# The first attention of a five-layer transformer kernel in another order, with part of the next MoE layer moved into it

## The chip, the cores and the metric

The kernel runs on all 8 cores of one Trainium2 chip. The time is that of the slowest core, in microseconds of the device. Each core has TensorE (PE, matmuls), VectorE (DVE), ScalarE (ACT), GpSimd (POOL) and SyncE (SP, which issues the DMAs), each with a queue of its own that it works off in order; they wait for one another through semaphores. A matmul writes PSUM, 8 banks of 128 partitions by 512 f32.

## What is computed

Two sequences of 1024 tokens, 128 features. Six residual layers, each behind a layer norm:

```python
x = x + 0.5 * L0_ffn(layernorm(x))     # dense MoE, 8 experts, top 2 gates
x = x + L0_attn(layernorm(x))          # 16 heads of 8, causal
x = x + 0.5 * L0_ffn(layernorm(x))     # the same weights again
x = x + 0.5 * L1_ffn(layernorm(x))     # mixture of two experts, perturbed weights
x = x + L1_attn(layernorm(x))          # 16 heads of 64, causal
x = x + 0.5 * L1_ffn(layernorm(x))
# L0_ffn: gates = sigmoid(u @ centroids.T), top 2 kept and normed
#   h = gelu(u @ W1[e] + b1[e]); out = sum_e gates[e] * (h @ W2[e] + b2[e])
# L0_attn: softmax(Q K^T / sqrt(8), causal) V, then WO
```

The change touches the second layer (the first attention) and the head of the third (the second run of the MoE).

## The kernel before, in words

Four cores share a sequence. Each of them computes the first four layers for all 1024 tokens by itself, as 8 tiles of 128 tokens or two halves (chunks) of 512; there is no exchange between cores.

**The first attention** (`attn0_...`, lines 969 to 1208) takes the heads in 4 groups of 4 and the queries in 2 halves: 8 sets, first the four of half 0, then the four of half 1. Its order on three engines is written out in strings (lines 66 to 84); each letter is a step and its number in the order is counted. On TensorE: `p` and `u` projections to Q, K and V; `m` scores for the row maxima (80), which VectorE reduces (line 1166); `r` a transpose of the maxima of a set (12), which ScalarE copies (line 1105) and SyncE moves by DMA into a row of Q (line 940); `s` the scores (80, line 983), which wait for that row, and on which ScalarE takes the exponential (line 1123); `v` the products with V (72 parts, line 1033), in bank 6 for half 0 and bank 7 for half 1; `t` four transposes of a set's sums (8, line 1046), which VectorE divides (`d`, lines 1186 and 1187); `f` transposes of a half's heads (line 1053); `o` the output projection of a half. `x` is the transposing of the second half of the attention's own input. The digit behind `m`, `r`, `s` and `t` is one of three PSUM slots of two banks; a step waits until the reader of the slot's last content is done. On ScalarE `e` is the exponential, `o` the copy of a set's sums, `z` the f16 copy behind `f` (line 1129); on VectorE `x` is a maxima reduction, `d` the division, `l` the low part behind `z` (line 1194), `a` the residual addition (line 1199), `n` the statistics of half 0 for the next norm. GpSimd masks the diagonals.

**The MoE layer** then norms all 8 tiles on VectorE (`norm_vector`, line 315: statistics, their aggregation, nine small steps for 1/sqrt, then `u` tile by tile, line 340), while TensorE runs 22 matmuls whose result nobody reads (`keep_warm`, line 403). TensorE transposes `u` with such fillers between (`transpose_tensor`, line 408); ScalarE copies each half to `uT` and `uH` (lines 428 and 429) and VectorE writes `uL` (line 436); 16 gate matmuls (line 780) and ScalarE's exponential (line 787) follow. Then 32 units run, 4 for each expert, a unit being 128 of the 512 hidden features: `hidden` makes three f16 products a half into PSUM banks 0 to 3 (lines 297 to 299), ScalarE the gelu (line 639), `outputs` multiplies with W2 into banks 6 and 7 (line 599, f32). For the odd units of the first six experts ScalarE and GpSimd split the hidden features into two f16 parts first (lines 526 and 517), and `outputs` uses the three-product form. VectorE adds an expert's result to `x`, weighted by its gate (line 675); the outputs of the next expert's first unit wait for this. Gate values are worked out on VectorE (lines 795 to 822), ahead of everything else of the units.

Between the units runs the search for the fifth layer's thresholds: VectorE and ScalarE count (lines 1307 and 1270), and a small matmul on TensorE adds the counts up (line 1349). In this run of the MoE these matmuls stand in TensorE's queue at units 1, 3, 4, 6, 7 and so on; each waits for its counts, and the next counts wait for its result. The one at unit 3 stands ahead of the hidden products of unit 5 and the outputs of unit 3.

## Time and profile before

| | us |
|---|---|
| three runs | 542.34, 535.41, 541.15 |
| their median | 541.15 |
| the profiled execution | 535.23 |
| its span, slowest core (core 2) | 533.5 |
| spans of the 8 cores | 521.9 to 533.5 |

The profile is of one more execution; its span runs from the first to the last instruction of the slowest core. Engines over this span: TensorE 484.1 us busy (91%), VectorE 358.4 (67%), ScalarE 331.6 (62%), GpSimd 187.4 (35%). A busy TensorE isn't TensorE at its peak: the granted clock stands beside it (1.00 is 2.4 GHz, 0.50 is 1.2 GHz). The first attention's maxima run from about 130 to 249 us, its end is at 271, the second MoE run ends at about 385.

### The profile page before, as it was taken

How to read it: one execution, taken by the hardware profiler on the slowest of the kernel's cores; microseconds unless marked ns; L12 is line 12 of the kernel's file. 1: busy time of each engine (PE TensorE's matmuls, PEld its weight loads, DVE VectorE, ACT ScalarE, POOL GpSimd, SP SyncE). 2: the span in 40 equal slices, each digit the busy share in tenths (PEclk: the TensorE clock that was granted, in tenths of full speed). 3: DMA queues.
4: the chain of work that ended last, by engine and by line, in shares of the span. 5: the costliest groups of instructions: out<-in, count | busy, mean ns of one | idle time of the engine just before them, and what ended most of it. 6: DMA issues, size and time to landing. Idle time of an engine off the chain costs nothing.

```text
span 533.5 us, 11308 instructions; the slowest of 8 cores (521.9 to 533.5 us)
## 1 busy us (share of the span) xinstructions
PE 484.1 (91%) x4430; PEld 307.5 (58%) x4430; DVE 358.4 (67%) x990; ACT 331.6 (62%) x506; POOL 187.4 (35%) x239
## 2 busy tenths in 40 slices
PE   7989999889899989998999999899999977689876
PEld 3657867675343322333557777678767734466745
DVE  5845677577878875886188679562564677778663
ACT  3757768644577874886539877773165045838825
POOL 4465554800124211212103333349723126447400
PEclk9989999999989975999799999999999998979998
DMA  7722231211000000000000111100040022201000
GB/s 179 200 94 80 80 112 47 80 41 40 2 2 3 1 2 0 2 3 2 1 1 2 41 41 41 40 2 11 11 100 0 1 60 60 60 19 44 2 2 10
DMA packets 12246, 20.27 MB, mean 38 GB/s; under 512 B 3225, under 2 KB 6690, under 8 KB 12066
## 3 DMA queue, kind: packets, MB, share of 16 engines
q1 hardware_dynamic: 12194, 19.55, 13.2%
q8 instruction: 35, 0.57, 0.5%
q14 instruction: 17, 0.14, 0.1%
HBM read 12.04 MB, written 4.33 MB: 31 GB/s over the span
## 4 chain that ended last, share of the span: by engine, by line
PE 63%; DVE 18%; ACT 6%; SPq 4%; issue 4%; DMA 3%; POOL 1%; DVEq 0%; ACTq 0%
PE psum L599 14%; PE psum L297 8%; PE psum L299 7%; PE psum L298 7%; PE psum L1033 6%; PE psum L983 3%; PE psum L1007 3%; DVE mx L1905 3%; DVE mx L1166 3%; ACT arena L1123 2%; DMA arena<-mrow 2%; DVE x L675 2%; DMA arena<-in_W 2%; PE psum L1013 1%; DVE miss L1307 1%
## 5 line engine op out<-in xcount | busy, mean ns | idle before, releaser
L639 ACT ACTIVATE arena<-psum,b 128x1024 f32<-128x1024 f32 (+1 forms) x80 | 82.6, 1040 | 35.9 <-PE psum L299 35.3
L1166 DVE TENSOR_REDUCE mx<-psum 128x8 f32<-128x1024 f32 (+1 forms) x80 | 87.6, 1115 | 25.7 <-PE psum L1007 19.9
L517 POOL TENSOR_TENSOR arena<-arena 128x512 f16<-128x512 f32 x48 | 54.6, 1158 | 97.7 <-ACT arena L526 97.7
L1123 ACT ACTIVATE arena<-psum 128x1024 f32<-128x1024 f32 (+1 forms) x80 | 72.6, 937 | 25.3 <-PE psum L983 24.7
L599 PE MATMUL psum<-ws,arena 128*128 128x128 f32 x640 | 79.2, 278 | 4.0 <-DVE x L675 4.0
L599 PEld LDWEIGHTS psum<-ws,arena 128*128 128x128 f32 x640 | 76.1, 192 | 8.8 <-issue 5.9
L1149 POOL TENSOR_SCALAR_AFFINE_SELECT arena<-arena 128x256 f32<-128x256 f32 x64 | 25.1, 406 | 101.8 <-ACT arena L1123 101.6
L675 DVE SCALAR_TENSOR_TENSOR x<-psum,gw,x 128x128 f32<-128x128 f32 x144 | 39.2, 342 | 30.8 <-PE psum L599 21.4
L297 PE MATMUL psum<-uH,ws 128*128 128x512 f16 x128 | 49.0, 383 | 0.5 <-ACT arena L639 0.5
L298 PE MATMUL psum<-uH,ws 128*128 128x512 f16 x128 | 48.9, 382 | 0.0
L299 PE MATMUL psum<-uL,ws 128*128 128x512 f16 x128 | 48.8, 381 | 0.0
L1033 PE MATMUL psum<-arena 128*32 128x256 f32 (+1 forms) x640 | 45.5, 400 | 0.2 <-ACT arena L1112 0.2
L297 PE MATMUL psum<-ws,arena 128*128 128x128 f16 x192 | 34.0, 221 | 2.6 <-POOL arena L517 2.6
L405 PE MATMUL psum<-identb 128*128 128x512 bf16 x137 | 32.8, 394 | 3.0 <-POOL maskt L2099 3.0
L983 PE MATMUL psum<-arena 32*128 32x512 f16 (+3 forms) x192 | 31.0, 360 | 4.5 <-DMA arena<-mrow 3.6
L1810 ACT ACTIVATE arena<-psum 128x512 f32<-128x512 f32 x36 | 21.7, 602 | 20.8 <-PE psum L1629 20.6
L299 PE MATMUL psum<-ws,arena 128*128 128x128 f16 x192 | 34.0, 221 | 0.0
L298 PE MATMUL psum<-ws,arena 128*128 128x128 f16 x192 | 34.0, 221 | 0.0
L1270 ACT ACTIVATE miss<-m2a,edge 128x512 f16<-128x512 uint16 x32 | 22.7, 712 | 14.0 <-DVE edge L1305 14.0
L1283 DVE TENSOR_TENSOR below<-psum,rank 128x4 f32<-128x4 f32 x31 | 5.0, 161 | 39.0 <-PE psum L1349 38.9
L1007 PE MATMUL psum<-arena 32*128 32x128 f16 (+2 forms) x320 | 29.2, 276 | 2.0 <-DVE mx L1166 1.2
L1270 ACT ACTIVATE miss<-key_in,edge 128x512 f16<-128x512 uint16 x32 | 22.7, 711 | 11.2 <-DVE edge L1305 11.1
(325 smaller groups left out, 1097.0 us busy)
## 6 DMA issues: line engine op xcount, KB each, us to landing
kept<-ws SPq DMA_DIRECT2D x8, 512.0 KB, 2.9
ws<-kept SPq DMA_DIRECT2D x8, 512.0 KB, 3.3
arena<-arena SPq DMA_DIRECT2D x24, 128.0 KB, 2.3
arena<-in_W SPq DMA_DIRECT2D x6, 384.0 KB, 6.7
arena<-in_PJ SPq DMA_DIRECT2D x2, 512.0 KB, 6.0
ws<-in_W SPq DMA_DIRECT2D x6, 128.0 KB, 6.7
x<-in_x SPq DMA_DIRECT2D x2, 256.0 KB, 4.0
arena<-in_W SPq DMA_DIRECT2D x2, 256.0 KB, 3.6
```

The source lines that it names most:

```text
L297: pe.matmul(out, lH, rH, start=start, stop=False, skip_group_check=skip)
L298: pe.matmul(out, lL, rH, start=False, stop=False, skip_group_check=skip)
L299: return pe.matmul(out, lH, rL, start=False, stop=stop, skip_group_check=skip)
L517: nc.gpsimd.tensor_tensor(fL[:, i % 2, r], fh[:, n % HB, r], fH[:, i % 2, r], ALU.subtract).then_inc(f.lo, 1)
L599: m = nc.tensor.matmul(b[:, t * D:(t + 1) * D], fh[:, n % HB, r], wo[:, w], start=first, stop=past, skip_group_check=True)
L639: nc.scalar.activation(dst, pre, func, bias=bias).then_inc(f.act, 1)
L675: m = nc.vector.scalar_tensor_tensor(out=xs[:, tt, :], in0=out_bank(e, c, tk)[:, t * D:(t + 1) * D], scalar=gw[:, e, tt:tt + 1], in1=xs[:, ...
L983: m = nc.tensor.matmul(o_[:, at:at + w_], k0[r, g, kt * P:(kt + 1) * P], q0[r, g, q:q + w_], start=True, stop=True)
L1033: m = nc.tensor.matmul(bank[6 + c][32 * j:32 * j + 32, q - c * CH:q - c * CH + w_], v0[:, kt, HG * g + j, :], probs_of(s, j // 2, h)[:, j ...
L1123: nc.scalar.activation(probs_of(s, hp, h)[:, :, 0:w_], slot0("s", v).rearrange("p (j n) -> p j n", j=2)[:, :, 0:w_], ACT.Exp, scale=float( ...
L1166: nc.vector.reduce_max(places[:, hp, :, at:at + (nb - 1) * step + 1:step], o_.rearrange("p (j s n) -> p j s n", j=2, n=P)[:, :, 0:nb, :], ...
L1270: nc.scalar.activation(miss[:, j, :].bitcast(F16), keys(r, j), ACT.Sign, scale=-1.0, bias=edge[:, part:part + 1], accum_out=cnt[:, j:j + 1 ...
```

## The change

The three strings are another order. In the new ones the steps of half 0 behind its sums (`t`, `d`, `f`, `z`, `l`, `o`, `a`) stand among those of half 1. New letters: `N` on VectorE norms half 0 whole, `X` transposes it on TensorE and splits it on ScalarE (bank 6), `M` writes its `uL`. `H` (TensorE), `G` (ScalarE, with the f16 copy for odd units) and `Y` (TensorE) are the hidden products, gelu and outputs of the units 0 to 3 of the second MoE run for half 0 only (`EARLY` = 4). The MoE run itself then norms, transposes and splits only half 1 (bank 7, 17 warm matmuls instead of 22), and its units 0 to 3 compute half 1 only; from unit 4 on nothing differs. ScalarE loads the Exp table ahead of that half's split. Semaphore counts take the four early units into account (`outputs_past`). Up to the last maximum, TensorE's string holds 69 `s`, 59 `v` and no `t` before, and 70 `s`, 56 `v`, 6 `t` and 1 `f` after.

```diff
@@ -64,23 +64,23 @@
 PE_ORDER0 = (
...
-    "v s2 m0 s1 s2 v v m0 r1 v m2 m1 s0 v v v m0 s2 v v s1 m2 s0 v v m1 m2 s0 s1 r2 t0 s1 t2 s0 s1 s2 t0 "
-    "v s1 s0 s2 v v v v s1 s0 v v v v v v v v t2 t1 t0 t2 t1 f f o o "
+    "m0 v v m2 m1 m0 s2 f v r1 s2 s1 m0 v v s2 v m0 s1 v s2 m1 s0 v s2 m1 v v s0 m2 m1 v s2 o r0 s1 v v "
+    "s2 s0 s1 t2 v v s0 s1 v v v v s2 s0 s1 X v v v v v v v H t2 H f H Y o Y H Y Y "
 ).split()
 ACT_ORDER0 = (
...
-    "e e e e e e r e e e o e e e e e r e e e e o e e r e e e e e e e e e o z z "
+    "e e e e e e o r e e e e e z r e e e e e e e e e r e o e e e e e e e e X o G G z G G "
 ).split()
 DVE_ORDER0 = (
...
-    "x x x x x x x x x x x x x x x x x x x x x x x x x x x x x x x d d d d d d d d l l a n a "
+    "x x x x L x x x x x x x x x x x x x x x x x x x x x d x x x x x x x d x x x x x x d x x x x x x x d "
+    "x x x x x x x x x x x x x x d x x x x x x x x x d x x x x x x l x x x x x x a N d M d l a "
 ).split()
@@ -372,13 +371,23 @@
+        def second_half_vector(dve, n, src, dst, seen):
+
+            dve.wait_ge(*seen)
+            link(dve, norm_half(dve, src, 1))
+            for t in range(TPC, T):
+                nc.vector.tensor_scalar(dst[:, t, :], src[:, t, :], mv[:, t, 0:1], nrm[:, 1, t:t + 1],
+                                        ALU.subtract, ALU.mult).then_inc(n.u, 1)
...
-        def transpose_half(pe, n, src, half, warm=0):
+        def transpose_half(pe, n, src, half, warm=0, place=None):
+
+            b = bank[half if place is None else place]
...
@@ -508,22 +517,37 @@
             pool.wait_ge(split.hi2, e + 1)
             nc.gpsimd.tensor_tensor(lo, wf[:, e % 2, DFF:WCUT], hi, ALU.subtract).then_inc(split.lo2, 1)
 
-        def halve_unit(pool, f, n):
+        def outputs_past(n, early):
+
+            return early + n + 1 if n < early else NCH * (n + 1)
+
+        def halve_unit(pool, f, n, early=0, first=False):
 
             i = HALVED.index(n)
-            pool.wait_ge(f.hi, i + 1)
-            for c in range(NCH):
+            pool.wait_ge(f.hi, (0 if first else early // 2) + i + 1)
+            for c in (0,) if first else (1,) if n < early else range(NCH):
                 r = EVERY.columns(c)
                 nc.gpsimd.tensor_tensor(fL[:, i % 2, r], fh[:, n % HB, r], fH[:, i % 2, r],
                                         ALU.subtract).then_inc(f.lo, 1)
 
-        def halve_scalar(act, f, n):
+        def halve_scalar(act, f, n, early=0, first=False):
 
             i = HALVED.index(n)
-            act.wait_ge(f.act, n + 1)
+            act.wait_ge(f.act, (0 if first else early) + n + 1)
             if i >= 2:
-                act.wait_ge(f.y, NCH * (HALVED[i - 2] + 1))
-            nc.scalar.activation(fH[:, i % 2, :], fh[:, n % HB, :], ACT.Copy).then_inc(f.hi, 1)
+                act.wait_ge(f.y, outputs_past(HALVED[i - 2], early))
+            r = EVERY.columns(0) if first else EVERY.columns(1) if n < early else slice(0, TOK)
+            nc.scalar.activation(fH[:, i % 2, r], fh[:, n % HB, r], ACT.Copy).then_inc(f.hi, 1)
+
+        def early_unit_scalar(act, f, n):
+
+            act.wait_ge(f.h1, n + 1)
+            if n >= HB:
+                act.wait_ge(f.y, n - HB + 1)
+            nc.scalar.activation(fh[:, n % HB, EVERY.columns(0)], hidden_bank(n, EVERY)[:, 0, :], ACT.Gelu,
+                                 bias=b1_0[:, n:n + 1]).then_inc(f.act, 1)
+            if n in HALVED:
+                halve_scalar(act, f, n, first=True)
 
         def ffn_gpsimd(pool):
 
...
@@ -559,18 +583,19 @@
-                    pe.wait_ge(f.act, n - 1)
+                    pe.wait_ge(f.act, (0 if first else early) + n - 1)
                 w = slice(q * P, (q + 1) * P)
-                for c in range(tk.chunks):
+                for c in (0,) if first else (1,) if n < early else range(tk.chunks):
                     if n == 0:
...
@@ -580,11 +605,12 @@
-                        pe.wait_ge(f.lo, NCH * HALVED.index(n) + c + 1)
+                        i = HALVED.index(n)
+                        pe.wait_ge(f.lo, early // 2 * c + i + 1 if n < early else NCH * i + c + 1)
                         if c == 0:
                             pe.wait_ge(split.lo2, e + 1)
-                    elif c == 0:
-                        pe.wait_ge(f.act, n + 1)
+                    elif c == chunks[0]:
...
@@ -624,21 +656,23 @@
-                    act.wait_ge(f.y, tk.chunks * (n - HB + 1))
-                act.wait_ge(f.h1, n + 1)
+                    act.wait_ge(f.y, outputs_past(n - HB, early) if early else tk.chunks * (n - HB + 1))
+                act.wait_ge(f.h1, early + n + 1)
                 bias = b1[:, n:n + 1]
                 pre = hidden_bank(n, tk)
                 dst = fh[:, n % HB, 0:tk.tiles * P].rearrange("p (c n) -> p c n", c=tk.chunks)
+                if n < early:
+                    pre, dst = pre[:, 1:, :], dst[:, 1:, :]
...
@@ -1066,7 +1109,30 @@
+            def next_tokens(_):
+                transpose_half(pe, moe[1].n, u, 0, place=6)
...
+            m = moe[1]
+            hidden, outputs = ffn_products(pe, m.f, E0, m.n, moe_weights, units_ready(1), EARLY)
+
+            def first_hidden(i):
+                if i == 0:
+                    pe.wait_ge(n.exp, ITEMS)
+                    pe.wait_ge(n.mxd, len(FILL_LIST))
+                    pe.wait_ge(n.rowd, len(ROWS0))
+                    pe.wait_ge(n.div, NS0 - 1)
+                hidden(i, True)
+
+            def first_outputs(i):
+                outputs(i, first=True)
...
@@ -1130,7 +1196,13 @@
-            steps = {"x": late_tokens, "h": high, "p": parts, "w": keep_v, "r": rows, "e": probs, "o": keep_sums, "z": results}
+            def next_tokens(_):
+                split_half_scalar(act, moe[1].n, 0, True, place=6)
+
+            def first_unit(i):
+                early_unit_scalar(act, moe[1].f, i)
+
+            steps = {"G": first_unit, "X": next_tokens, "x": late_tokens, "h": high, "p": parts, "w": keep_v, "r": rows, "e": probs, "o": keep_sums, "z": results}
             for kind, i in numbered(ACT_ORDER0):
                 steps[kind](i)
 
@@ -1200,10 +1272,13 @@
-            def early(_):
-                norm_early(dve, moe[1].n, x, (n.x, 1))
-
-            steps = {"L": late_tokens, "x": maxima, "d": divide, "l": low, "a": add, "n": early}
+            def next_norm(_):
+                first_half_vector(dve, moe[1].n, x, u, (n.x, 1))
+
+            def next_low(_):
+                split_half_vector(dve, moe[1].n, 0, place=6)
+
+            steps = {"L": late_tokens, "x": maxima, "d": divide, "l": low, "a": add, "N": next_norm, "M": next_low}
             for kind, i in numbered(DVE_ORDER0):
                 steps[kind](i)
 
@@ -2120,8 +2195,10 @@
 
             pool.wait_ge(*done[1])
             attn0_gpsimd(pool, tn0)
+            for n_ in HALVED[0:EARLY // 2]:
+                halve_unit(pool, moe[1].f, n_, first=True)
             for n_ in HALVED:
-                halve_unit(pool, moe[1].f, n_)
+                halve_unit(pool, moe[1].f, n_, EARLY)
             ffn_gpsimd(pool)
             attn1_weights_gpsimd(pool, tn1, (mix[0].n2.u, mix[0].n2.u0 + T))
             pool.wait_ge(*done[4])
@@ -2135,10 +2212,13 @@
             pe.wait_ge(const.maskb, 4)
             for k in (0, 1):
                 m = moe[k]
-                transpose_tensor(pe, m.n, u, (22, 22)[k], True)
+                if k == 0:
+                    transpose_tensor(pe, m.n, u, 22, True)
+                else:
+                    transpose_half(pe, m.n, u, 1, 17, place=7)
                 moe_gate_tensor(pe, m.n, m.g)
                 ffn_tensor(pe, m.f, E0, m.n, moe_weights, bias_tensor(pe, m.f, m.g, E0, EVERY, b2_0), search_tensor(pe, k),
-                           ready=lambda e: (loaded(k, e), (split.lo, e + 1 if k == 0 else E0)))
+                           ready=units_ready(k), early=k * EARLY)
                 if k == 0:
                     transpose_half(pe, norm["a0"], u, 0, 15)
                     pe.wait_ge(const.l0, 4)
@@ -2161,10 +2241,13 @@
                 m = moe[k]
                 if k == 0:
                     first_halves_scalar(act)
-                split_scalar(act, m.n, True)
+                    split_scalar(act, m.n, True)
+                else:
+                    nc.scalar.activation(table[:, :], ident[:, 0:1], ACT.Exp)
+                    split_half_scalar(act, m.n, 1, True, place=7)
                 moe_gate_scalar(act, m.g)
                 ffn_scalar(act, m.f, E0, EVERY, ACT.Gelu, b1_0, bias_scalar(act, m.f, E0, EVERY),
-                           search=search_scalar(act, k))
+                           search=search_scalar(act, k), early=k * EARLY)
                 if k == 0:
                     split_half_scalar(act, norm["a0"], 0, False)
                     attn0_scalar(act, tn0)
@@ -2191,9 +2274,10 @@
                 if k == 0:
                     norm_early(dve, m.n, x, (load.x, 16))
                     norm_vector(dve, m.n, x, u, (load.x2, 16), TPC)
+                    split_vector(dve, m.n)
                 else:
-                    norm_vector(dve, m.n, x, u, done[2], TPC)
-                split_vector(dve, m.n)
+                    second_half_vector(dve, m.n, x, u, done[2])
+                    split_half_vector(dve, m.n, 1, place=7)
 
                 def tops():
                     moe_gate_tops(dve, m.g)
```

## Rows read from the trace of the kernel before

**Rows 1.** List of cores: span, mean granted clock.
```profile
core 0: 521.9 us, clock 0.976
...
core 2: 533.5 us, clock 0.957
```
**Rows 2.** The maxima (line 1166) by source, core 0, then core 2.
```profile
L1166 DVE TENSOR_REDUCE mx<-psum x80: 680/1223/1227, 129.2 to 236.9; 128x8 f32<-128x1024 f32 x64, 128x4 f32<-128x512 f32 x16
...
L1166 DVE TENSOR_REDUCE mx<-psum x80: 680/1223/1227, 133.6 to 247.9; 128x8 f32<-128x1024 f32 x64, 128x4 f32<-128x512 f32 x16
```
**Rows 3.** Windows, core 2: length, busy us by engine, granted clock, DMA.
```profile
195.00:211.00 16.00, 15.99 (x110) 4.20 (x109) 7.48 (x9) 8.34 (x9) 1.58 (x4) 0.50 0.00 1
248.40:252.70 4.30, 1.96 (x17) 1.12 (x15) 2.08 (x6) 3.50 (x5) 1.22 (x4) 0.96 0.00 0
253.00:258.00 5.00, 5.00 (x30) 1.60 (x30) 0.55 (x2) 3.44 (x4) 0.01 (x1) 0.50 0.00 0
```
**Rows 4.** Window of the maxima on core 0, same columns.
```profile
129.00:237.00 108.00, 100.58 (x1139) 38.30 (x1138) 89.44 (x92) 85.02 (x118) 24.44 (x60) 0.98 0.01 2
```
**Rows 5.** Groups by line and form, 124 to 270: busy us, mean ns.
```profile
L1046 PE MATMUL psum<-ident,arena 128*128 128x128 f32 x32 | 4.9, 299 | 0.0
...
L1187 DVE TENSOR_TENSOR z<-psum,r 128x128 f32<-128x128 f32 x8 | 2.3, 291 | 0.3
...
L1186 DVE RECIPROCAL r<-psum 128x16 f32<-128x16 f32 x8 | 2.0, 251 | 13.6 <-PE psum L1046 13.6
```
**Rows 6.** Timeline, core 2, last maximum and next scores: start, us, instructions.
```profile
247.93 1.23 DVE L1166 TENSOR_REDUCE mx<-psum 128x8 f32<-128x1024 f32 x1 [0.20 <-PE psum L1013]
...
252.76 1.03 PE L983 MATMUL psum<-arena 32*128 32x512 f16 x4 [1.26 <-DMA arena<-mrow]
```
**Rows 7.** Timeline, the attention's end.
```profile
260.42 3.67 PE L1033 MATMUL psum<-arena 128*32 128x256 f32 x72
...
264.16 0.60 ACT L1112 ACTIVATE arena<-psum 128x512 f32<-128x512 f32 x1 [2.16 <-PE psum L1033]
...
267.99 0.60 ACT L1129 ACTIVATE arena<-psum 128x512 f16<-128x512 f32 x1 [0.37 <-PE psum L1053]
...
270.05 4.91 PE L405 MATMUL psum<-identb 128*128 128x512 bf16 x22
```
**Rows 8.** Timeline, norm and split of the MoE run, the Gelu table.
```profile
271.51 0.87 DVE L320 BATCH_NORM_STATS2 bn<-x 128x6 f32<-128x128 f32 x4
...
274.90 2.15 DVE L340 TENSOR_SCALAR u<-x,mv,nrm 128x128 f32<-128x128 f32 x8
...
278.59 0.69 DVE L436 TENSOR_TENSOR uL<-psum,uH 128x512 f16<-128x512 f32 x1 [0.33 <-ACT uH L429]
...
279.46 1.28 ACT L630 ACT_TABLE_LOAD   x1
...
280.75 0.20 ACT L630 ACTIVATE table<-ident 128x1 f32<-128x1 f32 x1
```
**Rows 9.** Timeline, units 0 to 4 of the MoE run.
```profile
284.13 2.27 POOL L517 TENSOR_TENSOR arena<-arena 128x512 f16<-128x512 f32 x2 [21.43 <-ACT arena L526]
...
285.41 1.08 DVE L816 TENSOR_TENSOR ga<-ga 128x64 f32<-128x64 f32 x1
...
286.54 0.22 PE L297 MATMUL psum<-ws,arena 128*128 128x128 f16 x1
...
287.74 0.28 DVE L822 TENSOR_TENSOR gw<-ga,gs 128x64 f32<-128x64 f32 x1
...
287.87 0.38 PE L297 MATMUL psum<-uH,ws 128*128 128x512 f16 x1
...
289.17 1.95 PE L599 MATMUL psum<-ws,arena 128*128 128x128 f32 x16
...
290.95 0.28 PE L1349 MATMUL psum<-cnt,ones 128*128 128x4 f32 x2
...
295.16 2.03 PE L599 MATMUL psum<-ws,arena 128*128 128x128 f32 x16
```

More of the change, by code:

```diff
@@ L546, in build, with ffn_products, hidden @@
         AHEAD_UNITS = 2
-        def ffn_tensor(pe, f, ne, n_, weights, bias, search=None, gate=(), ready=None):
+        def ffn_products(pe, f, ne, n_, weights, ready, early=0):
             tk = n_.tk
-            def hidden(n):
+            def hidden(n, first=False):
                 e, q = divmod(n, FC)
@@ L601, in outputs, with ffn_tensor @@
                     m.then_inc(f.y, 1)
+            return hidden, outputs
+        def ffn_tensor(pe, f, ne, n_, weights, bias, search=None, gate=(), ready=None, early=0):
+            tk = n_.tk
+            hidden, outputs = ffn_products(pe, f, ne, n_, weights, ready, early)
             units = ne * FC
```

44 lines of the change are left out of this document (28 added, 16 removed), and 16 rows, old and new, of tables (ACT_ORDER0, PE_ORDER0).

## The prediction

> **What bounds the kernel now.** Read the list of cores first: it says how much the cores of one execution differ. Core 2, the slowest, spans 533.5 us at a mean granted clock of 0.957, core 0 521.9 us at 0.976 [rows 1]. The row of the 80 maxima (line 1166), asked on both, shows where 6.6 us of this lie: from the first reduction's start to the last one's, core 0 needs 236.9 − 129.2 = 107.7 us, core 2 247.9 − 133.6 = 114.3 us [rows 2]. The windows name the cause: from 195 to 211 core 2 ran at 0.50, TensorE's 1.2 GHz level, with TensorE always busy and VectorE busy for 7.5 of 16 us. It falls once more ahead of the last scores: TensorE was busy for 1.96 of the 4.3 us from 248.4, and stood at 0.50 behind them [rows 3].
>
> At full clock no engine is full. On core 0 VectorE is busy for 89.4 and ScalarE for 85.0 of 108 us [rows 4]: three PSUM slots that each wait for a fill, a semaphore and a reader. I call 107.7 us the body.
>
> Then the timeline from the end of the attention on. The last products with V end at 260.42 + 3.67 = 264.09; call this V [rows 7]. The MoE layer can run freely once `uL` of the second half is there, at 278.59 + 0.69 = 279.28; call this U, V + 15.2 [rows 8]. Outputs of unit 4 begin at 295.16, U + 15.9 [rows 9]. The change works on these three stretches; behind them the code is the same.
>
> **Body.** Six of the eight token transposes (`t`) with their divisions (`d`), the first `f` and the first `l` move ahead of the last maximum; the counts of m, r, p and u don't change. A `d` is 0.25 + 0.29 us on VectorE, a `t` four matmuls of 0.30 us in flight, 0.6 us in all [rows 5]. Put wholly on VectorE they add 6 × 0.54 + 0.69 (`l`, as long as the like subtraction in [rows 8]) = 3.9 us to 89.4. In slots each `t` holds one of three for about 0.6 + 0.54 + 0.1 us, so 6 × 1.24 / 3 = 2.5 us. In the 18.6 us in which VectorE idles they could cost nothing. What the other interleaving of the strings is worth no row shows: the least is no cost at all, the most the full 3.9. I take 2.5, as the idle time is slot latency and the `t` take slots.
>
> **From the last maximum to V.** Now: the last reduction starts at 247.93, the first score that needs its row starts at 252.76 after a DMA wait [rows 6], V is at 264.09. Afterwards two scores and two parts of products with V fill the DMA wait where a `t`, a score, a `t` and a score did, and ahead of the row stands the first `o`. A part is 8 records, 3.67 us / 72 × 8 = 0.41 us [rows 7], a `t` 0.6: the filling is worth 0.4 us less. Seven scores of hp 1 and 13 parts follow as before, and the new `X` (four transposes, 0.5 us) joins them. `N`, the norm of half 0, takes about 5 us of VectorE (below) after the last maximum; the next thing behind it, `d` 6, is due for the fifth of the seven scores, some 8 us after that maximum: in time by 2 us. I take 0. The bounds: 5 us at 0.50 [rows 3] would be some 2.8 us shorter at full clock if the new filling keeps it (ScalarE's seven exponentials then bind), and half a microsecond longer if `H` 0 waits for `M`.
>
> **V to U.** Now the chain is: `o`-copy 0.6 from 264.16, five `t`, divisions, `f`, ScalarE's `z` to 268.59 (V + 4.5), `l`, `o`, and 22 warm matmuls from 270.05 (V + 6.0) [rows 7]. Afterwards only one half is left, but ScalarE has `G G` ahead of the last `z`. Copy until V + 0.7; `H` 0 (three matmuls of 512 columns, 0.64 us; half of the 1.30 us between 287.87 and 289.17 [rows 9]) until V + 0.8; table load 1.28 [rows 8] until V + 2.2; two gelus of 512 columns and the halving copy, each taken at the 0.60 of a 512-column copy [rows 7]; `z` runs V + 4.05 to V + 4.65, now V + 3.9 to V + 4.5. So the end of the last `o` stays, V + 6.2. Behind it TensorE has Y1, H3, Y2, Y3 (0.67 and 0.9 us a half: 1.33 / 2 from the two starts 286.54 and 287.87, 1.8 / 2 from the 16 matmuls of [rows 9]). Y2 ends at V + 8.3. Y3 is a halved unit: gelu of H3 to V + 8.2, copy to V + 8.9, GpSimd's subtraction 2.27 / 2 = 1.13 us [rows 9] to V + 10.1. So Y3 runs V + 10.15 to V + 10.85, after 1.8 idle us. Only then come the 17 warm matmuls, 4.91 / 22 = 0.22 us each: 3.7 us, to V + 14.5. Four transposes with three fillers 0.9, `uT` and `uH` 0.6 each, `uL` 0.69 give U at V + 17.4, against V + 15.2 now: **+2.2 us**. VectorE would be ready much earlier: add 0.7, statistics 0.87, then the 2.5 us that now lie between 272.38 and 274.90, less 0.3 for four tiles fewer, then four tiles of 0.27 [rows 8]: last tile V + 11.2. If that chain set U, it would be V + 13.4, 1.8 us earlier than now: the lower bound. If the warm matmuls ran at half clock, 3.7 us more: the upper. The way past TensorE's queue decides; I take its sum.
>
> Two more table loads (to Exp and back) stand in ScalarE's idle time ahead of the transposes and under VectorE's first count: no cost.
>
> The table load in the rows costs just itself: it starts at 279.46, takes 1.28 us, and ScalarE's next activation starts at 280.75, 0.01 us behind its end [rows 8]. The Trainium skill ("ScalarE: Activation LUTs", What ACT_TABLE_LOAD costs) states 1283 ns for the load and some 1380 ns of drain besides, 2.66 us for a switch. That speaks against a `G` ahead of `z`: by the page U would be another 1.4 us later and the time 543.4. By the rows it doesn't arise, and I go by the rows.
>
> **U to the outputs of unit 4.** TensorE is rid of half of four units: half of 4 × 1.30 + 2 × 1.33 + 2 × 1.9 us is 5.8 us [rows 9]. But what lets it go on there is not TensorE. VectorE's gate weights end at 288.02 (U + 8.7), then it takes the first search total and counts the next, and TensorE's total at 290.95 (U + 11.7) waits for that count; it stands in TensorE's queue ahead of the hidden products of unit 5 and the outputs of unit 3. The halved work ahead of it, gate matmuls included, would be done by about U + 9 and then wait for 2.5 us. Saved are only what is behind the total, half of unit 3's outputs, 0.67 us, and some 0.4 of the 1.08 us that the gate's multiplication takes under GpSimd's two subtractions [rows 9], of which one is left: **−1.1 us**. Bounds: −5.8, if nothing but TensorE bound, and 0.
>
> **Sum.** 2.5 + 0 + 2.2 − 1.1 = +3.6 us. The profiled execution took 535.23 us, its span 533.5 and 1.7 around it; so 538.8 by its own time. It is the lowest of four known (535.23, 535.41, 541.15, 542.34; mean 538.5), and the shown median is 5.9 above it. As a median moves with how the low clock falls, I add the sum to the mean of the four: **542 us**, no change that a measurement of about 2% (11 us) can tell.
>
> **Rivals.**
> A, paid in full: the work moved is worth its 5.8 us, and U is set by VectorE's chain. For it: from 286.54 on TensorE's products follow one another in [rows 9] with no gap but the total's. Against: the place of the total in the queue. −5.8 − 1.8 + 2.5 = −5.1: 533.4 us.
> B, the low clock comes into the head of the MoE layer: one stretch at 1.2 GHz that starts in the waits at Y3 and behind the outputs of unit 2. It decides from where TensorE's rows there stand at 0.50. The stretch of 16 us in [rows 3] would make 8 us of TensorE's work take 16 where TensorE bounds: 542.1 + 8 = 550 us, slower than before. For it: two idle times of 1.8 and 2.5 us that are not there now. Against: 4.3 us with 1.96 busy came before the fall in [rows 3], and warm matmuls stand between the two.
> C, the other order keeps the clock up in the attention: −2.8 at its end and −2.5 to −6.6 in its body (cores differ by up to 6.6 [rows 2]). About 535 us, with A 529. For it: `t`, `f` and `o` now fill waits. Against: the same DMA wait with hardly more under it.
> D, it doesn't do what it says, as the search and the gate hold the layer to its old times in full and the body pays 3.9: 2.5 more than forecast, 545 us, inside my range.
>
> The Trainium skill ("TensorE: Matmul & The Clock Gate", Part 1) has the gate pass half or all of the clock pulses by TensorE's activity, 1.2 or 2.4 GHz; both levels stand in [rows 3], and that is what B and C hang on.
>
> **Numbers.** Forecast with D 0.50 (its own range 537 to 547), A 0.22, B 0.16, C 0.12. The range for 8 in 10: 530 to 551. Below 530 lie the part of C that joins A and the best of A; above 551 a longer stretch than B's. Faster by over 2% (under 530.3): 0.13; slower by over 2% (over 552): 0.14; within: 0.73.
>
> **What would show it.** Last minus first maximum on core 0: 110 us, not 107.7. `z` 1 at about 4 us after V, right behind two gelus and a copy, with a gap of no more than 0.1 us around the table load. TensorE idle for over 1 us ahead of Y3, and 17 warm matmuls that end later than VectorE's last `u` tile by some 3 us. U at V + 17.4. TensorE waiting for over 2 us for the second search total, outputs of unit 4 at U + 14.8. Wrong would be: `u` later than the warm matmuls; outputs of unit 4 before U + 12; a body shorter than 107 us on every core.

## The result and the profile after

| | before | after | forecast |
|---|---|---|---|
| median us, 12 runs each | 539.99 | 539.31 | 542.0 |
| ratio of the comparison, 95% interval | | 1.006 [1.0033, 1.0087] | 1.007 |
| the profiled execution, us | 535.23 | 539.29 | 538.8 |
| body, least and median core | 107.6, 110.2 | 113.2, 114.8 | +2.5 |
| last maximum's start to V, median core | 16.2 | 14.6 | 0 |
| V to U, every core | 15.2 | 17.1 | +2.2 |
| U to the outputs of unit 4, every core but core 7 | 15.9 | 15.0 | −1.1 |
| first maximum to the outputs of unit 4, median core | 157.5 | 161.6 | +3.6 |

The time lies inside "no change that 2% can tell", and the interval shows a small loss, some 3.2 us. The medians of all runs hardly differ, as single disturbed executions weigh in them; the ratio leaves these out, and the profiled executions (4.1 us apart) and the last row (4.1) agree with it in size. V, U and the body are those of the prediction.

The list of cores after, against [rows 1]: core 3 is now the slowest, and the quickest core has moved up by 8.6 us, from 521.9 to 530.5.

```profile
core 0: 530.5 us, clock 0.970
...
core 3: 537.2 us, clock 0.954
```

The row of the 80 maxima on core 3, against [rows 2], and windows over the same stretch on the core with the shortest and one with the longest body, against [rows 4] (columns: window, its length, busy time and count of PE, PEld, DVE, ACT and POOL, granted clock, DMA share, GB/s):

```profile
L1238 DVE TENSOR_REDUCE mx<-psum x80: 681/1223/1227, 130.5 to 248.1; 128x8 f32<-128x1024 f32 x64, 128x4 f32<-128x512 f32 x16
```

```profile
129.10:242.30 113.20, 104.22 (x1136) 40.29 (x1138) 92.58 (x105) 86.03 (x119) 24.26 (x59) 0.97 0.01 2
```

```profile
130.50:248.10 117.60, 108.91 (x1136) 40.88 (x1138) 92.74 (x104) 86.32 (x119) 24.14 (x59) 0.91 0.01 2
```

VectorE is busy for 92.6 to 92.7 us where it was 89.4. The six `d` and the `l` are 3.9 us by themselves; their records overlap their neighbours' by the rest. VectorE's idle time hasn't shrunk to take it in; it is 20.6 us on core 4, which had 18.3 before (the halves of that body stand below). The clock column gives the time at the lower level, since 1 − clock is half of that share: on core 3 it was 2 × 0.09 × 117.6 = 21 us, on core 4 7 us. In the mean over all cores it is some 14 us after and 11 before. TensorE is busy for 104.2 of the 113.2 us on core 4.

Where the body's loss lies is seen on core 4, of before first and then of after, each body cut at the start of the 59th maximum; two windows of 8 us stand behind them:

```profile
129.40:207.90 78.50, 72.14 (x783) 27.65 (x784) 65.36 (x68) 62.08 (x90) 19.56 (x47) 0.98 0.01 2
207.90:237.00 29.10, 28.09 (x359) 10.54 (x359) 23.98 (x25) 22.77 (x28) 4.75 (x12) 1.00 0.01 2
```

```profile
129.10:209.30 80.20, 73.75 (x796) 28.90 (x795) 66.93 (x76) 62.87 (x91) 19.60 (x47) 0.98 0.01 2
209.30:242.30 33.00, 30.47 (x341) 11.38 (x344) 25.65 (x30) 23.16 (x29) 4.66 (x12) 0.95 0.01 2
161.10:169.10 8.00, 7.95 (x76) 2.78 (x74) 5.27 (x7) 5.43 (x8) 1.59 (x4) 0.79 0.00 0
225.10:233.10 8.00, 6.79 (x60) 2.48 (x58) 5.89 (x7) 3.52 (x5) 1.13 (x3) 0.79 0.01 2
```

Three quarters of the maxima cost 1.7 us more, the last quarter 3.9 us more: there VectorE has 1.7 us more work and 2.2 us more idle time, and one of the two low stretches (0.79 over 8 us) falls in it. The waits view of that last part (total us, times, longest), before and after, has VectorE's largest wait, for the first line of score matmuls, grow from 3.1 to 6.5 us:

```profile
DVE mx L1166 <- PE psum L1007: 3.1, 8, 0.5
```

```profile
DVE mx L1238 <- PE psum L1050: 6.5, 11, 1.5
```

The timeline of core 3 from the end of the body to U, against [rows 6 to 8]:

```profile
248.12 1.23 DVE L1238 TENSOR_REDUCE mx<-psum 128x8 f32<-128x1024 f32 x1 [0.16 <-PE psum L1056]
...
252.66 0.61 PE L1026 MATMUL psum<-arena 32*128 32x512 f16 x4 [1.10 <-DMA arena<-mrow]
...
261.21 1.51 PE L1076 MATMUL psum<-arena 128*32 128x256 f32 x32 [0.20 <-POOL arena L1221]
...
262.77 0.60 ACT L1178 ACTIVATE arena<-psum 128x512 f32<-128x512 f32 x1 [1.07 <-PE psum L1076]
...
263.39 1.28 ACT L547 ACT_TABLE_LOAD   x1
...
264.68 1.26 ACT L547 ACTIVATE arena<-psum,b 128x512 f32<-128x512 f32 x2
...
266.52 0.58 ACT L1195 ACTIVATE arena<-psum 128x512 f16<-128x512 f32 x1
...
268.76 0.69 DVE L1271 TENSOR_TENSOR x<-x,psum 128x512 f32<-128x512 f32 x1 [0.94 <-PE psum L298]
...
271.50 1.15 POOL L530 TENSOR_TENSOR arena<-arena 128x512 f16<-128x512 f32 x1 [3.65 <-ACT arena L540]
...
271.60 1.07 DVE L359 SCALAR_TENSOR_TENSOR nrm<-nrm 128x4 f32<-128x4 f32 x1
...
272.71 0.23 PE L296 MATMUL psum<-ws,arena 128*128 128x128 f16 x1 [1.78 <-POOL arena L530]
...
273.39 3.83 PE L414 MATMUL psum<-identb 128*128 128x512 bf16 x17
...
273.49 1.11 DVE L379 TENSOR_SCALAR u<-x,mv,nrm 128x128 f32<-128x128 f32 x4
...
277.06 0.27 PE L390 MATMUL psum<-ident,u 128*128 128x128 f32 x1
...
279.14 0.69 DVE L410 TENSOR_TENSOR uL<-psum,uH 128x512 f16<-128x512 f32 x1 [4.54 <-ACT uH L404]
```

V is 261.21 + 1.51 = 262.72, 14.6 us behind the last maximum. ScalarE's `z` starts at V + 3.8. TensorE waits 1.78 us at Y3 for GpSimd. VectorE's last `u` tile ends at 274.60, V + 11.9, and the 17 fillers hold the first transpose back till 277.06, V + 14.3. U is 279.83, V + 17.1.

The head of the MoE layer on the same core, against [rows 9]:

```profile
287.47 1.24 DVE L856 TENSOR_TENSOR gw<-ga,gs 128x64 f32<-128x64 f32 x1
...
291.21 0.36 PE L1424 MATMUL psum<-cnt,ones 128*128 128x4 f32 x2 [2.30 <-ACT miss L1345]
...
294.87 2.10 PE L625 MATMUL psum<-ws,arena 128*128 128x128 f32 x16
```

TensorE waits 2.30 us for the second search total at U + 11.4, and unit 4's outputs start at U + 15.0. The halved units have bought idle time there, as the place of the total in the queue let one expect.

Core 7 took 16.7 us. Its timeline, and the window around it, show the clock at 0.50 right behind that same wait: hidden products of 0.59 to 0.63 us instead of 0.38, for some 3.4 us.

```profile
288.37 0.35 PE L1424 MATMUL psum<-cnt,ones 128*128 128x4 f32 x2 [2.29 <-ACT miss L1345]
288.58 0.59 PE L296 MATMUL psum<-uH,ws 128*128 128x512 f16 x1
...
289.81 0.63 PE L296 MATMUL psum<-uH,ws 128*128 128x512 f16 x1
```

```profile
285.00:295.00 10.00, 7.71 (x49) 5.25 (x48) 8.11 (x28) 7.32 (x12) 2.06 (x3) 0.83 0.17 53
```

### The profile page after: what moved, and what is told of

It is laid out like the page before. It is cut to its first block, busy times and chain, and to the rows that moved or that the text cites. A ratio compares the mean times of both kernels' runs of the same rounds, so it can differ in the third digit from the quotient of the medians.

```text
span 537.2 us, 11320 instructions; the slowest of 8 cores (530.5 to 537.2 us)
## 1 busy us (share of the span) xinstructions
PE 485.3 (90%) x4425; PEld 310.4 (58%) x4425; DVE 360.7 (67%) x999; ACT 335.5 (62%) x515; POOL 187.4 (35%) x239
## 4 chain that ended last, share of the span: by engine, by line
PE 63%; DVE 16%; ACT 7%; DMA 4%; issue 4%; SPq 4%; POOL 1%; ACTq 0%; DVEq 0%
PE psum L625 15%; PE psum L296 8%; PE psum L297 7%; PE psum L298 7%; PE psum L1076 5%; PE psum L1026 3%; PE psum L1050 3%; DMA arena<-mrow 3%; DVE mx L1238 3%; PE psum L414 3%; DVE mx L1980 2%; ACT arena L1189 2%; DVE miss L1382 2%; DMA arena<-in_W 1%; DVE x L709 1%
## 5 line engine op out<-in xcount | busy, mean ns | idle before, releaser
L673 ACT ACTIVATE arena<-psum,b 128x1024 f32<-128x1024 f32 (+2 forms) x80 | 80.8, 1019 | 31.5 <-PE psum L298 31.0
L625 PE MATMUL psum<-ws,arena 128*128 128x128 f32 x640 | 81.2, 281 | 4.0 <-DVE x L709 4.0
L625 PEld LDWEIGHTS psum<-ws,arena 128*128 128x128 f32 x640 | 78.2, 195 | 9.1 <-issue 5.9
L1026 PE MATMUL psum<-arena 32*128 32x512 f16 (+3 forms) x192 | 29.6, 349 | 6.9 <-DMA arena<-mrow 5.0
L296 PE MATMUL psum<-ws,arena 128*128 128x128 f16 x192 | 33.6, 219 | 2.1 <-POOL arena L530 2.1
L298 PE MATMUL psum<-ws,arena 128*128 128x128 f16 x192 | 33.5, 219 | 0.0
L297 PE MATMUL psum<-ws,arena 128*128 128x128 f16 x192 | 33.5, 219 | 0.0
```

Source lines behind the costliest of these rows:

```text
L296: pe.matmul(out, lH, rH, start=start, stop=False, skip_group_check=skip)
L297: pe.matmul(out, lL, rH, start=False, stop=False, skip_group_check=skip)
L298: return pe.matmul(out, lH, rL, start=False, stop=stop, skip_group_check=skip)
L625: m = nc.tensor.matmul(b[:, t * D:(t + 1) * D], fh[:, n % HB, r], wo[:, w], start=first, stop=past, skip_group_check=True)
L673: nc.scalar.activation(dst, pre, func, bias=bias).then_inc(f.act, 1)
L1026: m = nc.tensor.matmul(o_[:, at:at + w_], k0[r, g, kt * P:(kt + 1) * P], q0[r, g, q:q + w_], start=True, stop=True)
```

## The experiments

Four kernels went first. The theory was the prediction's own ledger; the rivals were named beside each.

**Fewer warm matmuls.** 17 fillers ahead of the second half's transposes become 3:

```diff
-                    transpose_half(pe, m.n, u, 1, 17, place=7)
+                    transpose_half(pe, m.n, u, 1, 3, place=7)
```

> The changed kernel with 3 warm matmuls instead of 17 ahead of the second half's transposes. Theory (TensorE's queue sets the start of the MoE run: the 17 warm matmuls end 2.5 us after VectorE's last u tile): from the last product with V to the second half's uL 14.5 us instead of 17.1, all cores alike, the rest unchanged, so 2.6 us less in all (ratio to the kernel before about 1.001 instead of 1.006). Rival (the warm matmuls keep the clock up): the granted clock stands at 0.50 somewhere in the 20 us behind, and the gain is under 1 us or a loss.

Measured: V to U 14.1 us on every core, 3.0 less than in the changed kernel; U to unit 4 stays 15.0; 534.63 us (4 runs), ratio to before 0.9884 [0.9714, 1.0054]. Timeline of its core 6:

```profile
259.42 1.51 PE L1076 MATMUL psum<-arena 128*32 128x256 f32 x32 [0.20 <-POOL arena L1221]
...
271.60 0.81 PE L414 MATMUL psum<-identb 128*128 128x512 bf16 x3
...
271.70 1.11 DVE L379 TENSOR_SCALAR u<-x,mv,nrm 128x128 f32<-128x128 f32 x4
...
274.36 0.69 DVE L410 TENSOR_TENSOR uL<-psum,uH 128x512 f16<-128x512 f32 x1 [1.54 <-ACT uH L404]
```

The fillers end before VectorE's tiles do (272.41 against 272.81), so VectorE's chain sets U. From V on, through the tail and the head, the clock stayed at 1.00 on every core: here the fillers cost 3 us and bought nothing. The ratio's interval is wide; that the path was TensorE's queue is shown by the stage alone.

**H3 ahead of `o`.** TensorE's tail `… H Y o Y H Y Y` becomes `… H Y H o Y Y Y`, so that the split of unit 3 starts earlier; the 17 fillers stay:

```diff
-... v v v v v v v H t2 H f H Y o Y H Y Y
+... v v v v v v v H t2 H f H Y H o Y Y Y
```

> The changed kernel with the hidden products of unit 3 ahead of the last output projection (H f H Y H o Y Y Y instead of H f H Y o Y H Y Y). Theory: TensorE's 2 us idle ahead of Y3 comes from the chain H3, gelu, f16 copy, GpSimd's subtraction; started 2 us earlier it is over in time, the idle goes from 2.0 us to under 0.3, and the second half's uL comes at 15.3 us behind the last product with V instead of 17.1. Rival (H3 delays the last o, whose addition sets the chain on VectorE): the addition ends 0.6 us later and uL gains under 1 us.

Measured: V to U 15.2 us on core 3, as expected, but 15.2 to 16.4 over the cores; 538.47 us (10 runs), ratio 1.006 [1.0008, 1.0112], the same as the changed kernel's. The profiled execution is one of 576.62 us, in which the cores' mean clocks lie between 0.836 and 0.893. From V to U core 3 had 0.95, core 6, with the 16.4, had 0.82: the longer values are clock. The wait at Y3 goes, and on core 3 the stage is 1.9 us shorter; that this reaches the kernel's time isn't seen in this run.

**The new interleaving without the moved steps.** The kernel before with the new places of m, s, v, p, u and r; every `t`, `d`, `f`, `z`, `l`, `o` behind the last maximum; no early units. Two places, against the string of the changed kernel:

```diff
-... m2 m1 t2 s0 v v s1 m2 s0 v v m1 r2 ... m0 s2 f v r1 s2 ...
+... m2 m1 s0 v v s1 m2 s0 v v m1 r2 ... m0 s2 v r1 s2 ...
```

> The kernel before with the new interleaving of m, s, v, p, u and r on all three engines, but all t, d, f, l and o behind the last maximum as before, and no early units. Body is the time from the first to the last maximum's start. Theory (the six t with their d are what lengthens the body): 107.6 us on cores with little low clock, as before. Rival (the other interleaving of m, s and v costs by itself): 110 us or more on every core. As six t were bounded at 3.9 us and the body grew by 5.6 us on the cores with the least low clock, I expect something between, 109 us.

Measured: a miss by 8 us and more. Bodies of 117.2 to 126.4 us where some 109 was expected; 543.6 us (8 runs), ratio 1.0117 [1.006, 1.0174]. VectorE's work is back at 89.4 us, but TensorE stood at 1.2 GHz for 23 to 51 us of each body, 33 in the mean, against some 11 before and 14 after. Two cores can be set side by side, this one's core 1 (117.2 us, 23 us low) and the changed kernel's core 3 (117.6 us, 21 us low): at nearly the same clock the body without the `t` is hardly shorter. The rival, that the interleaving costs by itself, said 110 us or more on every core, and it holds as a number; with so much more low clock the whole bodies don't show how much of it is interleaving. Their last quarters do (below).

**No early units.** Half 0 is still finished inside the attention, but units 0 to 3 run whole afterwards:

```diff
-        EARLY = FC
+        EARLY = 0
-... v v H t2 H f H Y o Y H Y Y
+... v v t2 f o
```

> The changed kernel without the early units: no H, G, Y, EARLY = 0, all else as changed, so half 0 is still normed, transposed and split inside the attention. Theory (the early units cost about as much as they give): the last z comes 1 us earlier, the chain to uL 12.5 to 13.5 us instead of 17.1, from uL to the outputs of unit 4 15.9 us instead of 15.0, in sum 2.7 to 3.7 us less than the changed kernel. Rival (the moved products pay): at least 1 us more than the changed kernel.

Measured: V to U 12.8, U to unit 4 16.7, together 29.5 us; the changed kernel has 32.1, the one before 31.1. 535.93 us (10 runs), ratio 0.9991 [0.9946, 1.0035]. Without the four early units these stages are 2.6 us shorter than with them, about what the theory expected (2.7 to 3.7). Beside the first experiment (14.1 + 15.0 = 29.1) it gives their worth once the fillers are right: 0.4 us. With H3 moved as well (13.2 + 15.0, further below) it is 1.3 us, on cores that keep the clock.

The second four asked whether the body's loss comes from the strings, and whether the search total can be moved.

**The old order with the moved steps put in.** The interleaving of before, six `t` and `d`, the first `f`, `z` and `l` inserted by hand where their inputs are ready, the changed tail, 3 fillers; one of the places, against the string of before:

```diff
-... s2 u m1 s0 m2 s1 v s0 m2 s1 v v m0 r2 ...
+... s2 u m1 t0 s0 m2 s1 v s0 m2 s1 v v m0 r2 ...
```

> The changed kernel with the interleaving of p, u, m, r, s and v of the kernel before, into which six t with their d, the first f, z and l are put (three scores behind the copy that each waits for), the changed kernel's tail from the last maximum on, and 3 warm matmuls. Theory after the body-only run (the other interleaving costs about 3 us, the t about 1 us): body 108.5 to 109.5 us on cores with under 5 us of low clock, where the changed kernel has 111.5 and the kernel before 107.6. Rival (six more slot uses cost what they hold of slots and VectorE): 110.5 us or more.

Measured: bodies of 121.6 to 136.4 us, 558.78 us (4 runs), ratio 1.0376 [1.027, 1.0482]. This is the largest miss of the study: no core comes near the theory's 109.5, and the rival's "110.5 us or more" is passed by 11 us on the best core, more than its cause can give. The time at 1.2 GHz is 31 us in the mean of the cores. The clock isn't all of it: core 6, with 14 us of it, takes 121.6 us, a core of the changed kernel with as much (core 1) 114.8. The stretch up to V is longer too, 16.7 to 17.5 us. The waits view of core 6 names one reason, scores that take the slot of a `t` and wait for its division (weight loads first, then matmuls):

```profile
PEld psum L1026 <- DVE z L1259: 8.3, 6, 1.9
...
PE psum L1026 <- DVE z L1259: 6.9, 6, 1.6
```

So the moved steps and the interleaving don't add up: the new order is one in which the `t` fit, the old one isn't.

**A later search.** With 3 fillers, the search's first total, and with it all that follow, comes three units later in TensorE's queue:

```diff
-        FIRST_TOTAL = (4, 1)
+        FIRST_TOTAL = (4, 4)
```

> The changed kernel with 3 warm matmuls and the search of this MoE run begun three units later (totals at units 4, 6, 7, 9, 10 instead of 1, 3, 4, 6, 7). Theory (the second search total in TensorE's queue is what keeps the early units from paying): from uL to the outputs of unit 4 10.0 to 11.0 us instead of 15.0, set by the gate weights and one combine on VectorE; that is 4 to 5 us less than with 3 warm matmuls alone, if the later end of the search costs nothing behind. Rival (gate weights and ScalarE hold it anyway): over 13.5 us.

Measured: U to unit 4 11.8 us, 3.2 less than with the total in its old place (10 to 11 was expected). So the total was what held the halved units. But the kernel took 542.44 us (4 runs), ratio 1.0113 [1.0042, 1.0183]. Its two edits give 3.0 and 3.2 us in these stages, and it is 3.1 us slower than the changed kernel by the medians: some 9 us are given back. In the profiled executions the time from unit 4's outputs to the end is 251.6 us on the median core, with 3 fillers alone it was 241.1. At 375 to 385 GpSimd's work behind the search now lies beside VectorE's norm for the fourth layer. One group of VectorE's, by form, in the window 370 to 395 of core 0, with the early search (the kernel with 3 fillers) and then with the late one (busy us, mean ns | idle before):

```profile
L339 DVE TENSOR_SCALAR u<-x,mv,nrm 128x128 f32<-128x128 f32 x8 | 2.8, 424 | 0.0
```

```profile
L339 DVE TENSOR_SCALAR u<-x,mv,nrm 128x128 f32<-128x128 f32 x8 | 6.9, 936 | 0.0
```

This group is 4.1 us of the loss; where the rest arises wasn't followed up.

**The same search in the kernel before**:

> The kernel before with the search of the second MoE run begun three units later, nothing else. Theory: here TensorE has the whole units 0 to 3 and is nearly full, so from uL to the outputs of unit 4 15.0 to 15.5 us instead of 15.9, under 1 us of gain, ratio 0.998 to 1.0. Rival (the search held this kernel as well): 13 us or less and a ratio of 0.995 or lower.

Measured: U to unit 4 15.6 us instead of 15.9, a gain under 1 us as expected: with whole units TensorE itself takes this time, and the total cost next to nothing. The expected ratio (0.998 to 1.0) was missed: 546.36 us (4 runs), ratio 1.0165 [1.0088, 1.0242], with a like loss behind (248.4 us from unit 4's outputs to the end, 238.4 before).

**All three together**, the old order with `t`, H3 ahead of `o`, 3 fillers, the late search:

> The old interleaving with the t put in, 3 warm matmuls, the hidden products of unit 3 ahead of the last output projection, and the later search, all in one. If the gains add up against the changed kernel (body -2.5, warm -3.0, H3 -1.5 or less as the norm's chain then binds, search -4.5): 11 us less than the changed kernel, some 8 us less than the kernel before, ratio 0.985. If low clock or the search's later end takes it back: 0.995 or above.

Measured: V to U 13.2, U to unit 4 11.8, as their parts say; bodies of 124 to 129 us and the loss behind the search; 561.35 us (6 runs), ratio 1.0295 [1.0199, 1.0392]. The two edits that had failed alone outweigh the two that worked.

What worked was then put on the changed kernel by itself.

**3 fillers and H3 ahead of `o`:**

> The changed kernel with 3 warm matmuls and the hidden products of unit 3 ahead of the last output projection. From the last product with V to uL 13.2 us, as in the combined kernel, to the outputs of unit 4 15.0 more; 3.9 us less than the changed kernel on every core. If that reaches the time, the ratio to the kernel before is 0.999; if low clock eats it, 1.005 or more.

Measured: V to U 13.2 on every core; 534.61 us (13 runs) beside 537.91 of before (29 runs), ratio 0.9972 [0.9942, 1.0001]. Timeline of core 0:

```profile
261.00 1.51 PE L1076 MATMUL psum<-arena 128*32 128x256 f32 x32 [0.20 <-POOL arena L1221]
...
270.93 0.81 PE L414 MATMUL psum<-identb 128*128 128x512 bf16 x3
...
272.78 0.33 PE L390 MATMUL psum<-ident,u 128*128 128x128 f32 x1 [1.03 <-DVE u L379]
...
275.03 0.69 DVE L410 TENSOR_TENSOR uL<-psum,uH 128x512 f16<-128x512 f32 x1 [1.54 <-ACT uH L404]
```

TensorE now waits 1.03 us for VectorE ahead of the first transpose. U is 275.72, V + 13.2: the lower bound that the prediction gave for VectorE's chain was 13.4. U to unit 4 is 15.0 on four cores and 16.5 to 16.7 on the other four, where the clock falls behind the second total as on core 7 above. No kernel of the study has a lower median, and its interval still touches no change.

**Totals closer together.** On top of that, totals 2 to 4 at units 4, 5 and 6:

```diff
+            return places if call == 0 else [places[0], (4, 1), (5, 1), (6, 1)] + places[4:]
```

> As the kernel with 3 warm matmuls and H3 first, but with the second, third and fourth search total of this MoE run at units 4, 5 and 6 (were 3, 4, 6); from the fifth on nothing moves, so the search ends where it did. Theory: from uL to the outputs of unit 4 12.0 to 12.8 us instead of 15.0, nothing lost behind, ratio 0.995. Rival (four totals in four units bind VectorE and ScalarE): the time is given back by unit 8, ratio as without the move.

Measured: U to unit 4 13.7 us, 1.3 less (12.0 to 12.8 was expected), but 535.97 us (12 runs), ratio 0.9971 [0.9929, 1.0013], the same as without: the waits at the totals come back at the next units, as the rival had it. The change of the search doesn't pay here.

**Two ways into the body**, both on the changed kernel. First the `t` of sets 4 and 5 into bank 6, which is idle then, so that they take no slot:

```diff
-                pe.wait_ge(*freed0(n, "t", s))
+                if s not in (4, 5):
+                    pe.wait_ge(*freed0(n, "t", s))
...
-                    m = nc.tensor.transpose(slot0("t", s)[:, i * P:(i + 1) * P], ...
+                    m = nc.tensor.transpose((bank[6] if s in (4, 5) else slot0("t", s))[:, i * P:(i + 1) * P], ...
```

> The changed kernel, but the transposes of the sets 4 and 5 write bank 6, which is idle then, instead of one of the three slots (the first f waits for their divisions). Theory (a t costs the slot that it holds): body 0.8 us shorter than the changed kernel at equal low clock, so 110.8 us on cores with 4.5 us of low clock where the changed orders have 111.6. Rival (a t costs TensorE's and VectorE's place in the queue, not the slot): no difference over 0.3 us.

Then the divisions of sets 0 to 5 cut to their reciprocal, with the multiplication left out:

```diff
+                if s < 6:
+                    nc.vector.reciprocal(r0[:, ts, hs], strips[:, :, :, DH0]).then_inc(n.div, 1)
+                    return
```

> The changed kernel without the multiplication by the reciprocal in the divisions of sets 0 to 5 (the reciprocal stays; z0 is cleared once before the attention, so the heads of these sets come out as zero). VectorE has 6 x 0.33 = 2.0 us less ahead of the last maximum. Theory (VectorE's queue: what is added to it ahead of the last maximum lengthens the body one for one, as 3.3 us more of its work went with 3.8 us of body at equal low clock): 109.6 us on cores with 4.5 us of low clock and 111.1 on those with 6.8, where the changed orders have 111.5 and 113.0. Rival (the other interleaving costs the time): under 0.5 us less.

Measured: ratios 1.004 [1.0011, 1.007] and 1.0075 [1.0033, 1.0118], 538.98 and 539.11 us (10 runs each), and at the same clock the same body. These are the windows of the body on a core of each (first the `t` in bank 6, then the short division), both with 7 us at the lower clock, as core 4 of the changed kernel with 113.2:

```profile
130.50:243.50 113.00, 104.21 (x1136) 40.33 (x1138) 92.63 (x105) 86.05 (x119) 24.26 (x59) 0.97 0.01 2
```

```profile
131.40:244.40 113.00, 103.97 (x1136) 40.02 (x1138) 90.84 (x98) 86.02 (x119) 24.22 (x59) 0.97 0.01 2
```

In the second VectorE has 1.7 us less work, and the body is as long as before. Neither slots nor VectorE's queue is where the `t` and `d` are paid.

## Why the prediction was nearly right, and where it was not

**Body: the term that was mis-sized.** Forecast +2.5 with bounds 0 to 3.9. The least body went from 107.6 to 113.2, the median from 110.2 to 114.8. A part of this is clock: the shortest body of the changed order, core 4 of the first experiment, took 111.6 us, with 3.4 us at the lower clock, as core 4 of before with 107.6. So at a like clock the new order costs 4.0 us, the upper bound that I had given for `d` and `l` put wholly on VectorE, and the rest is the second low stretch. The same two runs of the changed body show its price: up to the 59th maximum core 4 of the changed kernel, with the stretch at 161 to 169, takes 80.2 us, the one without it 78.7, 1.5 us. The reason that I gave, three slots and the time that each `t` holds one, fell: two `t` in another bank took at most 0.3 us off at a like clock. So did its rival: 1.7 us less in VectorE's queue took off as little.

What the interleaving costs and what the moved steps cost can be read apart in the last quarter of the body, from the start of the 59th maximum to that of the last, on cores with about as much low clock. First the old interleaving (core 4 of the kernel before with the later search, where nothing differs up to here), then the new one without the moved steps (core 3), then the changed kernel (core 0):

```profile
217.30:249.00 31.70, 30.80 (x359) 10.82 (x361) 24.22 (x24) 22.89 (x28) 4.75 (x12) 0.90 0.01 2
```

```profile
216.60:250.10 33.50, 30.02 (x329) 10.21 (x333) 24.41 (x25) 23.01 (x28) 4.64 (x12) 0.90 0.01 2
```

```profile
210.10:244.60 34.50, 31.90 (x341) 11.79 (x345) 25.94 (x29) 23.47 (x29) 4.63 (x12) 0.90 0.01 2
```

The new interleaving by itself costs 1.8 us: TensorE, idle for 0.9 us in the old one, is idle for 3.5. The moved steps cost 1.0 more. In the first three quarters the new interleaving without the steps took 81.6 us (core 1) where the kernel before took 80.9 (core 3), each with 10 us at the lower clock: 0.7 us of the 1.7 there. So the step of the prediction that failed is that the interleaving was put at nothing, as "no row shows" its worth; it costs some 2.5 of the 4.0 us, and the moved steps 1.5 to 2, less than the 2.5 they were given. This rests on one execution of each kernel. Why the steps cost what they do stays open. TensorE's own queue is the rival that no run tests, and the prediction passed it over: it read VectorE's 89.4 and ScalarE's 85.0 us in [rows 4] and not TensorE's 100.58 of 108 in the same line. On core 4, up to the 59th maximum, TensorE's busy time grew by 1.6 us and the stretch by 1.7.

**Last maximum to V: 0 forecast, −1.6 measured, inside the bounds.** Before, TensorE was busy for 1.96 of 4.3 us ahead of the row's arrival and then stood at 0.50 [rows 3]. Afterwards it is busy for 3.19 of the like 4.3 us on core 3, and the 5 us behind it are at 1.00; windows of core 3, then of core 4:

```profile
248.60:252.90 4.30, 3.19 (x53) 1.77 (x49) 3.85 (x16) 3.31 (x5) 1.50 (x4) 1.00 0.00 0
253.00:258.00 5.00, 4.63 (x62) 1.89 (x60) 2.23 (x11) 3.88 (x4) 0.00 (x0) 1.00 0.01 3
```

```profile
242.80:247.10 4.30, 3.15 (x51) 1.74 (x49) 3.85 (x16) 3.31 (x5) 1.54 (x4) 1.00 0.00 0
247.10:252.10 5.00, 4.63 (x40) 1.64 (x40) 2.30 (x11) 3.03 (x4) 0.07 (x1) 0.66 0.00 0
```

Seven cores kept the clock and took 14.6 us. Core 4 did nearly the same work, fell to 0.66 and took 16.0. What sets it apart lies further back: its low stretch in the body's last quarter lasted 3.4 us, those of the other seven 6.8 to 17.1. The same holds in the profiled executions of all kernels with this order up to V (the changed kernel and seven of the experiments, without the execution of 576.62 us): the clock fell again ahead of V on all 17 cores whose low time in the last quarter was 3.4 us, and on none of the 47 others. I had held the filling to be hardly more than before; it is 1.2 us more, and rival C's first half held on seven cores. Its second half, a better clock in the body, went the other way. `N` ended at 254.94, 5.6 us behind the end of the last maximum, and the seventh `d` started right behind its last tile, 1.0 us after its transposes were done (253.86); TensorE shows no wait for it.

**V to U: +2.2 forecast, +1.9 measured, by the way that was given.** `z` at V + 3.8 (forecast 4.05), idle time at Y3 1.78 (1.8), fillers to V + 14.3 (14.5), U at V + 17.1 (17.4). The fillers' share is 3.0 us by the first experiment, the wait at Y3 is worth 0.9 more, by the kernel with H3 moved as well. VectorE's last tile came at V + 11.9 and not V + 11.2, since one of its small steps waits out GpSimd's subtraction (below); it doesn't set U here.

The table load of 1.28 us stands with no gap: ScalarE's copy ends at 263.37, the load runs from 263.39 to 264.67, the gelu starts at 264.68. The Trainium skill's further 1.38 us for a switch ("ScalarE: Activation LUTs", What ACT_TABLE_LOAD costs) doesn't appear at this place.

**U to the outputs of unit 4: −1.1 forecast, −0.9 measured.** The second total is what holds the queue (2.30 us of wait, 11.4 behind U), and moving it alone gave 3.2 us at this place and 0.3 at the same place of before. Rival A, full pay for the moved work, needed both the fillers and the total to be harmless, and neither was. Rival B, the low clock in this head, came on one core of eight and at the place that it named, behind the wait for the total, but at a price of 1.7 us and not 8: the stretch was short. Core 7 wasn't the slowest core, so this execution's time doesn't hold it.

**Sum.** +3.6 forecast; the stages give 157.5 to 161.6, +4.1, and the ratio +3.2. The agreement is in part luck: the body took 2 us more than forecast and the attention's end 1.6 us less. Behind the outputs of unit 4, where the code is the same, the median core takes 240.3 us instead of 238.4, which the sum leaves out and nothing here explains. The change brought no gain for two reasons. What ended the stages behind V were fillers queued behind the four half units and a small total, both left in their places, so that these stages together became 1.0 us longer and not shorter. And the body pays 4.6 us on the median core, more than any stage gives back; with fillers and H3 put right the ratio is still 0.9972 [0.9942, 1.0001].

## What to carry to other kernels

Work that is moved ahead of a fixed number of warm matmuls makes these fillers pure delay; count them anew, and look at when the engine that they wait beside is done. Before halving an engine's work, look for small instructions in its queue that wait for somebody else's chain: the time goes to them. Read the busy time of every engine before a stretch is put down to latency: here TensorE had 28.1 of 29.1 us in the last quarter of the body, and an order that let it idle there cost at once. When a queue's order is changed, compare stages at the same granted clock, as an order's effect on the clock can be larger than the work that was moved.

## What the runs showed of the hardware

**TensorE's clock follows the order, and not the transposes alone.** Taking six groups of four 0.3 us transposes and one `f` out of the new order raised the time at 1.2 GHz in the body from 14 to 33 us in the mean. Putting them into the old order raised it as well, from 11 to 31. Fourteen fillers of 0.22 us less in the tail cost no clock by themselves, with H3 moved as well four cores of eight fell a little later. Two cores with the same busy time in the last DMA wait (3.19 and 3.15 of 4.3 us) went two ways. That busy time didn't tell which, but the fall before did: where the low stretch that begins at 224 to 232 us lasted only 3.4 us, a second one of 3.4 us began 20.5 us after the first had begun, on 17 cores of 17, and where it lasted 6.8 us or more there was none before V, on 47 of 47. No run shows why. Such a second stretch made the way to V 1.4 us longer (16.0 instead of 14.6).

**VectorE waits out a GpSimd operation.** A step on 128 × 4 elements took 1.07 us beside GpSimd's 1.15 us subtraction (271.60), gate weights 1.24 us (287.47) where the same row lay free at 0.28 us with the late search, and `u` tiles 936 instead of 424 ns beside a busy GpSimd. The Trainium skill ("SBUF — State Buffer", Who interferes with whom) says that a VectorE instruction with two SBUF inputs contends with a GpSimd instruction that reads SBUF, as does one in a two-port mode, and is blocked for the whole of it if GpSimd got there first. The rows agree: the two small steps end with the subtraction, at 272.67 against 272.65 and 288.71 against 288.58. It is also a part of the late search's price, since that moved GpSimd's work beside VectorE's norm.
